# Layer 1's key and value weights mixed during layer 0's first steps, GpSimd's weight scaling moved behind its last step, and part of a normalisation moved to ScalarE

### Which function is being tuned?

```python
mod = (_silu(L0_c) @ L0_wmod).reshape(L0_c.shape[0], 6, 1, -1)
sa, ca, ga, sb, cb, gb = (mod[:, k] for k in range(6))
h = _layernorm(x) * (1 + ca) + sa
x = x + ga * _L0_attn_ref(h, W_Q, W_K, W_V)
h = _layernorm(x) * (1 + cb) + sb
x = x + gb * _L0_ffn_ref(h, w_gate, w_up, w_down)
...                                   # the same six vectors from L1_c, L1_wmod
h = _layernorm(x) * (1 + ca) + sa
q, k, v = h @ Wq + bq, h @ Wk + bk, h @ Wv + bv
scores = jnp.einsum('blhd,bmhd->bhlm', q, k) * 0.125
attn = jnp.einsum('bhlm,bmhd->blhd', scores, v)
x = x + ga * (attn.reshape(b, l, -1) @ Wo + bo)
h = _layernorm(x) * (1 + cb) + sb
x = x + gb * (moe(h) + sigmoid(h @ gate_w.T) * shared(h))    # w_down of each expert
```

### What was edited?

Four things move. The products that mix layer 1's key and value weights go from layer 0's last steps to before and into step 0, with MIX made before step 0, and their evictions go into steps 0 and 1; one of them takes the place of four filler products on TensorE. Layer 1's gates and the row vectors made from them go from steps 0 and 1 to steps 7 and 8. GpSimd's scaling of the output weight and of the nine down weights goes from steps 1 to 9 to behind the last step. The normalisation of layer 0's pairs 3 to 7 goes from GpSimd to ScalarE, ahead of the exponentials in its program.

```diff
...
         MV = sb("MV", [128, 4, T, 2])
         VE = sb("VE", [128, 4, T])
         NM = sb("NM", [128, T])
+        NZ = sb("NZ", [128, T])
         NMK = sb("NMK", [128, 3, T])
         RS = sb("RS", [128, 4, T])
         Z = sb("Z", [128, 2, 2, D])
...
             return v.unsqueeze(2).broadcast_to([128, HD0, H0, HD0])
         K1 = 13
-        KB = (4, 0, 4, 1)
+        KB = (5, 6, 2, 7)
         AB = (0, 3)
...
             modulation(0)
+            def front_z(p):
+                if p == 3:
+                    act.wait_ge(S("shift0"), 1)
+                act.wait_ge(S("zT_ps"), p - 1)
+                for j in range(2):
+                    t = 2 * p + j
+                    nc.scalar.activation(Z[:, p % 2, j, :], X[:, t, :], ACT.Identity, bias=NZ[:, t:t + 1],
+                                         scale=RS[:, 0, t:t + 1]).then_inc(S("z"), 1)
+
             def front_hT(p):
                 act.wait_ge(S("zT_ps"), p + 1)
                 if p == 0:
...
             def layer1_diag():
-                act.wait_ge(S("gate_ok"), 2)
-                act.wait_ge(s_w1, 128)
+                act.wait_ge(S("gate_ok"), 3)
                 nc.scalar.activation(DG[:, 0, :], ident, ACT.Identity, scale=GT[:, 1, 1:2]).then_inc(S("diag"), 1)
                 nc.scalar.activation(DG[:, 1, :], ident, ACT.Identity, scale=GS1[:, :]).then_inc(S("diag"), 1)
                 nc.scalar.activation(DG[:, 2, :], ident, ACT.Identity, scale=GBO[:, :]).then_inc(S("diag"), 1)
             def layer1_mix():
-                act.wait_ge(S("gate_ok"), 3)
+                act.wait_ge(S("gate_ok"), 2)
+                act.wait_ge(s_w1, 128)
                 nc.scalar.activation(MIX[:, :], ident, ACT.Identity, bias=ROWM[:, :], scale=ONEC[:, 1, 0:1])\
                     .then_inc(S("mix"), 1)
                 nc.scalar.activation(BQU[:, :], BQC[:, :], ACT.Copy, scale=UNIT).then_inc(S("mix"), 1)
...
             front_exp(1)
             mid_tvT(0, 0)
             mid_tvT(0, 1)
+            layer1_mix()
             act.wait_ge(S("gate_ok"), 1)
             act.wait_ge(s_wi, 32)
             nc.scalar.activation(WD0g[:, :], WD0i[:, :], ACT.Identity, scale=GT[:, 0, 1:2]).then_inc(S("wd0_scaled"), 1)
...
                     mid_aT(m, 1)
                 if b is not None:
                     back_silu(b, 1)
+                if n is not None and n > 2:
+                    front_z(n)
                 if f is not None:
                     front_exp(f)
                 if i == 0:
...
                     back_h2T(m)
                 if n is not None:
                     front_hT(n)
-                if i == 0:
+                if i == PAIRS - 1:
                     layer1_diag()
                     act.wait_ge(s_we, 96)
                     act.wait_ge(S("one_c"), 2)
                     nc.scalar.activation(RW[:, 0:NK], RT[:, :], ACT.Identity, scale=ONEC[:, 1, 1:2]).then_inc(S("rw"), 1)
                     nc.scalar.activation(RW[:, NK:2 * NK], RT[:, :], ACT.Identity, scale=MOD[:, 1, 3:4])\
                         .then_inc(S("rw"), 1)
-                if i == 1:
-                    layer1_mix()
             act.wait_ge(S("constants_set"), 3)
...
                     pe.wait_ge(S("h2T"), p + 1)
                     if p == 0:
                         pe.wait_ge(S("w0_cast"), 1)
-                        pe.wait_ge(S("wd0_ok"), 1)
+                        pe.wait_ge(S("kv_w"), 2)
                     else:
                         pe.wait_ge(S("silu"), 2 * p)
                         pe.wait_ge(S("hid"), 2 * p)
+                if part == 2 and p == 0:
+                    pe.wait_ge(S("kv_w"), 4)
                 for n in (2 * part, 2 * part + 1):
                     w = (0, 1, 2, 5, 3, 4)[n]
                     last = mm(B[5 + n // 2][:, 256 * (n % 2):256 * (n % 2) + 256],
...
             def back_down(p):
                 pe.wait_ge(S("hid"), 2 * (p + 1))
                 if p == 0:
-                    pe.wait_ge(S("wd0_ok"), 1)
-                    pe.wait_ge(S("rowb"), 1)
+                    pe.wait_ge(S("kv_w"), 3)
                 elif p < PAIRS - 1:
                     pe.wait_ge(S("x2"), p)
                 for j in range(2):
...
             def sum_tokens(a, b):
                 if a == 0:
-                    pe.wait_ge(S("kv_w"), 2)
+                    pe.wait_ge(S("qkv_sb"), T)
                 pe.wait_ge(S("z3"), b)
                 for t in range(a, b):
                     last = mm(B[0][:, 0:D], Z3[:, t, 0:D], Z3[:, t, 0:D], start=(t == 0), stop=(t == T - 1))
...
             def weight_q(h):
-                if h == 0:
-                    pe.wait_ge(S("kv_w"), 4)
                 for n in range(4):
                     last = mm(B[1 + h][:, 128 * n:128 * n + 128], W1[:, 0, 512 * h + 128 * n:512 * h + 128 * n + 128],
                               MIX[:, :], start=True, stop=True)
...
                 if n == 0:
                     pe.wait_ge(S("mix"), 1)
                     pe.wait_ge(s_w1, 128)
-                    pe.wait_ge(S("x1"), T)
-                if n == 1:
-                    pe.wait_ge(S("qkv_sb"), T)
-                if n == 2:
-                    pe.wait_ge(S("kv_w"), 1)
                 if n == 3:
-                    pe.wait_ge(S("h2T"), PAIRS)
+                    pe.wait_ge(S("wd0_ok"), 1)
                 mm(B[KB[n]][:, :], MIX[:, :], W1[:, 1 + n // 2, 512 * (n % 2):512 * (n % 2) + 512], start=True, stop=True)\
                     .then_inc(S("kv_w_ps"), 1)
             def row_vectors():
                 pe.wait_ge(S("diag"), 3)
-                mm(B[2][:, 0:384], ones, DG[:, :, :].rearrange("p k d -> p (k d)"), start=True, stop=True)
+                pe.wait_ge(S("x1"), T)
+                mm(B[4][:, 0:384], ones, DG[:, :, :].rearrange("p k d -> p (k d)"), start=True, stop=True)
                 pe.wait_ge(S("rw"), 2)
-                mm(B[2][:, 384:384 + 2 * NK], ones, RW[:, :], start=True, stop=True).then_inc(S("rowb_ps"), 1)
+                mm(B[4][:, 384:384 + 2 * NK], ones, RW[:, :], start=True, stop=True).then_inc(S("rowb_ps"), 1)
             def z3T(g):
                 if g >= 2:
...
             mid_sum_heads(0, 1)
             mid_fold(0, 0)
             mid_fold(0, 1)
-            keep_clock(4)
+            weight_kv(0)
             for i in STEPS:
                 n, f, a, m, b, _ = lead(i)
                 if f is not None and i > 0:
...
                 if m is not None:
                     mid_back(m, 0)
                     mid_back(m, 1)
-                if i == 1:
-                    row_vectors()
+                if i == 0:
+                    weight_kv(1)
                 if b is not None:
                     back_gu(b, 2)
                 if i == PAIRS - 1:
-                    weight_kv(0)
                     back_down(b)
                 if a is not None:
                     mid_sum_heads(a, 0)
                     mid_sum_heads(a, 1)
+                    if i == 0:
+                        weight_kv(2)
                     mid_fold(a, 0)
                     mid_fold(a, 1)
+                    if i == 0:
+                        weight_kv(3)
                 if m is not None:
                     back_T(m)
                 if n is not None and n > 0:
                     front(n)
-                if i == PAIRS - 1:
-                    weight_kv(1)
                 if i == PAIRS:
-                    weight_kv(2)
+                    row_vectors()
                     sum_tokens(0, 4)
                 if b is not None and i != PAIRS - 1:
                     back_down(b)
                 if i == PAIRS:
-                    weight_kv(3)
                     sum_tokens(4, 2 * (PAIRS - 1))
             sum_tokens(2 * (PAIRS - 1), T)
...
                 link(V.tensor_scalar(GS1[:, :], GT[:, 1, 0:1], SCALE1, None, ALU.mult))
                 dve.wait_ge(s_w1, 128)
                 V.tensor_scalar(GBO[:, :], GT[:, 1, 0:1], BO[:, 0:1], None, ALU.mult).then_inc(S("gate_ok"), 1)
+
+            def layer1_row():
+
                 dve.wait_ge(S("one_c"), 2)
                 link(V.scalar_tensor_tensor(out=ROWM[:, :], in0=ONEC[:, 1, 0:1], scalar=-SHIFT, in1=MOD[:, 1, 0:1],
                                             op0=ALU.mult, op1=ALU.add))
...
             mid_p1(0, 0)
             mid_p1(0, 1)
             front_sum(1)
+            one_plus(1)
+            layer1_row()
             for i in STEPS:
                 n, f, a, m, b, c = lead(i)
                 if m is not None:
...
                     mid_p1(a, 1)
                 if f is not None:
                     front_max(f)
+                if i == 1:
+                    weight_kv(2)
+                    weight_kv(3)
                 if c is not None:
                     back_x2(c)
                     stats(c, 2, "x2", c + 1, "mv3")
...
                     mid_x1(m, 0)
                     mid_x1(m, 1)
                     stats(m, 1, "x1", 2 * m + 2, "mv2")
-                if i == PAIRS:
```

(42 more changed lines are left out.)

### What does the profiler show before the change?

The page is one execution under the profiler, slowest core; times in us unless marked ns, Lnnn a source line. Parts: engine busy times, 40 slices in busy tenths (PEclk is TensorE's granted clock), DMA queues, the critical chain, the costliest instruction groups (busy, mean ns, idle before and its releaser), DMA issues.

```text
span 283.0 us, 4719 instructions
## 1 busy us (share of the span) xinstructions
PE 232.1 (82%) x1358; PEld 170.6 (60%) x1358; DVE 181.1 (64%) x588; ACT 122.5 (43%) x273; POOL 173.3 (61%) x259
## 2 busy tenths in 40 slices
PE   7787589969997999999996588999998989869300
PEld 3456458859885898688895254667654647435200
DVE  2387785984888895652498955667765557445304
ACT  2343266745784854334257934443433332322000
POOL 1479943989899885630013047677777777777530
PEclk9899959998999999999997959999999999997955
DMA  5899300000000000000000712121212121222186
GB/s 156 282 375 418 139 1 0 3 0 0 2 0 1 0 3 0 2 0 1 2 3 0 145 24 52 44 57 49 56 49 58 51 54 48 56 54 52 46 247 198
DMA packets 17146, 19.33 MB, mean 68 GB/s; under 512 B 2561, under 2 KB 14466, under 8 KB 16866
## 3 DMA queue, kind: packets, MB, share of 16 engines
q1 hardware_dynamic: 13906, 12.89, 14.4%
q0 software_dynamic: 2496, 5.16, 7.2%
q10 hardware_dynamic: 720, 0.98, 1.0%
HBM read 14.36 MB, written 4.67 MB: 67 GB/s over the span
## 4 chain that ended last, share of the span: by engine, by line
PE 36%; DMA 9%; DVE 8%; issue 5%; ACT 5%; POOL 4%; SPq 1%; POOLq 0%; DVEq 0%
PE bank L1026 7%; DMA WM<-z_rows,GI 6%; PE bank L1044 5%; PE bank L705 3%; PE bank L955 3%; DMA W1s<-y_rows 2%; PE bank L941 2%; PE bank L719 2%; DMA y_rows<-W,DI 2%; PE bank L676 2%; PE bank L946 2%; POOL WM L1702 2%; PE bank L1034 2%; PE bank L1016 2%; SPq L285 1%
## 5 line engine op out<-in xcount | busy, mean ns | idle before, releaser
L1702 POOL DMA_INDIRECT WM<-z_rows,GI x39 | 37.8, 970 | 26.5 <-DMA z_rows<-Z 14.9
L1710 POOL DMA_INDIRECT y_rows<-W,DI x39 | 38.4, 985 | 13.6 <-issue 8.8
L1026 PE MATMUL bank<-WGU,W 128*128 x78 | 41.0, 609 | 0.0
L599 ACT ACTIVATE W<-bank 128x256 f32<-128x256 f32 x39 | 14.9, 383 | 42.5 <-PE bank L1026 42.5
L1504 DVE TENSOR_SCALAR W<-bank,WROW 128x128 f32<-128x128 f32 x39 | 13.7, 350 | 27.8 <-PE bank L1044 19.6
L1044 PE MATMUL bank<-WD1g,A 128*128 x156 | 26.7, 294 | 1.5 <-DVE A L1497 1.5
L1044 PEld LDWEIGHTS bank<-WD1g,A 128*128 128x128 f32 x156 | 20.8, 193 | 9.7 <-issue 8.4
L705 PE MATMUL bank<-H2T,WGU 128*128 128x256 f32 x96 | 25.4, 392 | 0.0
L1016 PEld LDWEIGHTS bank<-CF,WM 128*128 128x128 f32 x39 | 5.5, 141 | 28.2 <-DMA WM<-z_rows,GI 19.7
L592 ACT ACTIVATE W<-bank,MOD,ONEC 128x128 f32<-128x128 f32 x39 | 17.7, 454 | 6.8 <-PE bank L1016 6.7
L1170 DVE TENSOR_TENSOR P<-QN,bank 128x1024 f32<-128x1024 f32 x16 | 18.5, 1200 | 2.3 <-PE bank L670 2.3
(11 more groups left out here) (235 smaller groups left out, 553.9 us busy)
## 6 DMA issues: line engine op xcount, KB each, us to landing
WGU<-wgu_dram SPq DMA_DIRECT2D x1, 2048.0 KB, 10.6
W1s<-y_rows SPq DMA_DIRECT2D x6, 256.0 KB, 5.1
z_rows<-Z SPq DMA_DIRECT2D x4, 260.0 KB
X<-x_in_dram SPq DMA_DIRECT2D x4, 256.0 KB, 4.9
WD<-wd_dram SPq DMA_DIRECT2D x1, 1024.0 KB, 12.5
out_dram<-X SPq DMA_DIRECT2D x4, 256.0 KB, 2.6
WM<-wmod_dram ACTq DMA_DIRECT2D x2, 384.0 KB, 4.5
WM<-z_rows,GI POOLq DMA_INDIRECT x39, 2.6
```

What stands on the lines that cost most here:

```text
L1026: mm(B[2 + j % 2][:, :], XT[j % 3], w[:, bass.ds(e * (2 * FE), 2 * FE)], start=True, stop=True)\
L1702: G.indirect_dma_start(GX[j % GATHERS], None, z_dram.ap(), bass.IndirectOffsetOnAxis(GI[:, j:j + 1].bitcast(U32), 0))\
L1710: G.indirect_dma_start(y_dram.ap(), bass.IndirectOffsetOnAxis(DI[:, j:j + 1].bitcast(U32), 0), YX[j % SCATTERS], None).then_inc(S(f"scatte ...
```

### How long did it take before?

| what | us |
|---|---|
| median of 3 runs | 284.33 |
| the profiled execution | 284.78 |
| its span | 283.0 |
| PE (TensorE) busy in the span | 232.1 |
| DVE (VectorE) busy | 181.1 |
| POOL (GpSimd) busy | 173.3 |
| ACT (ScalarE) busy | 122.5 |
| stretch 50 to 60 us: PE, DVE, ACT, POOL busy | 9.53, 8.80, 7.34, 9.66 |
| stretch 60 to 70 us: the same | 7.71, 6.13, 3.96, 8.99 |
| stretch 80 to 90 us: the same | 8.18, 9.15, 6.74, 9.26 |

### What was predicted before the run?

GpSimd was taken to bound layer 0's steps 2 to 4, with VectorE next. From 284.33 us, 3.0 for three steps, 3.5 for steps 0 to 2 and 0.7 at the end gave 277.1 us, range 273.5 to 281.3.

### Did it help?

Faster: a run takes 2.3% less time than it did.

The changed kernel takes 277.71 us, the median of 4 runs (277.53 to 278.45), against 284.25 us for the kernel before in the same comparison (284.10 to 284.76): a ratio of 0.9772, 95% interval 0.975 to 0.9794, so 6.5 us less. The profiled execution took 277.66 us with a span of 275.8 us, 7.2 us under the 283.0 us of before.

A forecast was written before the change was run, and what follows sets the result against it.

The forecast's parts named there:

- Steps 0 to 2: Start of layer 0's pipeline: gates off VectorE, GpSimd's scaling gone and its relief in step 0, together 3.5 us less.
- The end: End of layer 0's pipeline: three of four products leave the chain, 0.7 us less; GpSimd's scaling there costs nothing.
- GpSimd's relief: Step 0 of layer 0: less GpSimd work starts the feed-forward's input 0.9 us sooner.
- GpSimd's delay at the start of step 2: Layer 0, step 2: scaling holds GpSimd from 49.98 to 53.78 us while the products behind it have their inputs.
- Steps 3 to 5: Layer 0's GpSimd-bound steps: 1.0 us less for each of three, 3.0 us, with VectorE next at about 10.7 us.
- Two reliefs of GpSimd: Layer 0's steps: one scaled weight (0.72 to 1.50 us) and a pair's normalisation (0.88 us) leave GpSimd, about 1.6 us together.
- The rival, ScalarE late for its exponential: Five steps each delayed by ScalarE's 0.88 us, step 1 lengthened by VectorE's evictions: 286 us; chance of slower 0.06.

### Why the total was forecast right though two of its terms were wrong

The time was forecast at 277.1 us and measured at 277.71, inside the range of 273.5 to 281.3. The kernel became faster because GpSimd no longer sets the pace of layer 0's steps 2 to 4, which shrank from 37.89 to 32.78 us, and because layer 0 reached step 1 3.97 us sooner, with the gates off VectorE and TensorE's clock up; the end gave 1.13 us back. That the sum came out right is luck: a gain counted too low met a loss that was counted as a gain.

A step is timed here by its second normalisation on ScalarE. Forecast were 3.5 us for steps 0 to 2, 3.0 for the three steps behind them and 0.7 for the end. Measured are 6.28 us up to step 2 (62.28 to 56.00 us), 2.81 in steps 3 to 5, then losses of 0.39 in steps 6 and 7, 1.13 at the end and 0.37 in the rest: 7.2 us of span.

- **Steps 0 to 2: right in direction, too small by almost half.** The forecast named 2.3 us for the gates taken off VectorE, took back 1.4 for the evictions of the early key and value weights and added 0.9 for GpSimd's relief, 1.8 in all, so that 1.7 of its 3.5 are left for GpSimd's delay at the start of step 2. That delay's end shortened step 2 by 2.31 us (13.24 to 10.93), and with the scaling alone moved step 2 took 10.84. Up to step 1 the gain was 3.97 us. With gates, row vectors and scaling put back and the early weights kept, step 1's second normalisation came at 47.02 us, against 45.07 in the changed kernel and 49.04 before, and the scaling began only at 47.97. So the gates and row vectors brought 1.95 us, of which 0.43 was there before step 0 began, and the early weights, which the forecast had counted as a loss, came with a gain of 2.02. What the forecast didn't name is the clock: all four kernels with early weights ran from 36 to 42 us at a granted clock of 1.00, the four without them at 0.50 or 0.72, and at 0.50 two groups of products took 4.84 us that take 2.59 at 1.00. How much of the 2.02 us is the clock alone wasn't isolated; two executions of the same program up to there, at 0.72 and at 0.50, reached step 1 at 47.79 and 49.04 us.
- **Steps 3 to 5: near in size, but not made as forecast.** The forecast took 1.0 us off each, because GpSimd set their pace and VectorE would be next with 10.7 us of work. Measured are 1.47, 1.33 and 0.01 us. In the kernel before, only step 4 ends in a wait for GpSimd (1.51 us); step 3 was long because TensorE, after 2.23 us without work, ran it at a granted clock of 0.86 (its twelve products with the down weight took 2.74 us, against 1.50 at 1.00), and step 5 took 10.85 us already. VectorE isn't next: in the changed kernel it is busy for 9.57 and 9.65 of the 10.92 and 10.93 us of steps 3 and 4, and the chain that ended last runs through TensorE (6.67 us) and ScalarE (4.19 us).
- **Two reliefs of GpSimd were added up that replace each other.** The forecast took 0.72 to 1.50 us of scaling and 0.88 us of normalisation together. With the scaling alone taken out of the steps of the kernel before, steps 2 to 4 took 33.26 us; with the scaling left in and the normalisation on ScalarE, beside early key and value weights, 34.57 us; with both 32.78, where the kernel before takes 37.89. In the changed kernel, putting the normalisation back on GpSimd left the time at 277.36 us, with a ratio of 0.9781 against 0.9772. One relief is nearly enough, because then another loop sets the pace, at 10.8 to 10.9 us a step.
- **The end: wrong in sign, the step that failed.** The prediction said that the end gains 0.7 us and that GpSimd's scaling, done before the experts' weights are asked for, "costs nothing". The scaling was done in time, and still it cost 1.26 us, because it ran beside VectorE's last normalisation, for which TensorE waits: 2.02 us for two instructions that take 0.76 us alone. With the scaling held until that normalisation is over, the two fell back to 0.76 us, the end from 12.57 to 11.31 us, and the kernel took 275.89 us (ratio 0.9721 against 0.9772). In the kernel before with the scaling moved alone, one of the two instructions took 3.65 us longer than alone, and nearly the whole pipeline gain was lost: that kernel took 284.26 us and was no faster than the kernel before (ratio 1.008), and with the scaling held it took 279.71 us and was (ratio 0.9859). The products' own share was smaller too: 0.52 us with all four gone and nothing in their place, 0.13 with the row vectors there (11.44 to 11.31 us).
- **The rival, ScalarE late for its exponential: wrong.** The moved normalisation does stand on the chain that ended last, ahead of the exponential, with 0.77 us in each of steps 2 to 4. But it takes the place of a wait: with the normalisation back on GpSimd a step falls only from 10.92 to 10.85 us, because the second normalisation (at 55.88 us) then follows GpSimd's scalars (55.65 to 55.85 us).

That GpSimd holds VectorE up is what the Trainium skill says in "SBUF — State Buffer", section "Who interferes with whom": a VectorE instruction with two SBUF inputs contends with a GpSimd instruction that reads SBUF, and one in a mode that uses two ports contends with GpSimd as well; whichever issues first has the shared ports for its whole length, and the other is blocked. The traces agree that the VectorE instructions take longer beside GpSimd (0.63 us and 1.39 us against 0.16 and 0.60). Where a wait would end with the GpSimd instruction then running, the measurement goes further: GpSimd's weights follow one another at 0.69 us (6.19 / 9), and in the kernel with the scaling moved alone VectorE's instruction took 3.65 us longer, until the last of them was done.

What stays open: how much of the 2.02 us that came with the early weights is TensorE's clock, since no run changes the clock alone; and why in one kernel VectorE came in between two of GpSimd's instructions and in another had to wait for them all.

### What carries over to other kernels?

Work moved off a busy engine's critical stretch isn't free because it ends before its consumer asks: look at what stands beside it at its new place, above all at short VectorE instructions on the critical path next to a batch of GpSimd's, and hold the batch back by one wait until they are through. Two reliefs of the same engine don't add up once another loop sets the pace; read that loop's length first, on the chain that ended last and not from busy times. A filler product for TensorE can be useful work that has to be done anyway, which keeps its clock up and shortens the end.

### What did the runs show of the hardware?

A VectorE instruction on 128x2 elements lasted 3.81 us instead of 0.16 while GpSimd ran nine scalings back to back (118.38 to 124.57 us), and ended 0.01 us after the last of them; in the kernel with the normalisation moved as well it lasted 3.81 us again. In both it was issued 2.39 us into GpSimd's nine weights; in the changed kernel, 0.79 us into them (117.46 against 116.67 us), it lasted 0.63 us. TensorE's clock fell twice in the kernel before (0.50 from 36 to 42 us, 0.83 from 60 to 70, the second behind 2.23 us without work), and the same kernel's 19 runs on one chip lay between 279.30 us at a mean granted clock of 0.943 and 286.75 us at 0.906; the changed kernel's four lay within 0.92 us of each other.
